# A layer with batch-normalised attention and a ternary feed-forward block: the feed-forward activations are split into f16 halves and transposed by DMA, in one stream with attention

## The chip, the cores and the metric

The kernel runs on one NeuronCore of a Trainium2 chip. The metric is the device time of one execution in microseconds (us), the median of several runs. TensorE is PE, VectorE is DVE, ScalarE is ACT, GpSimd is POOL, and SyncE, whose queue issues most of the DMAs, is SP.

## What is computed

The input x has 4 batches of 1024 tokens with 128 channels. The layer adds two branches to x:

```python
xn = layernorm(x)
out = x + attention(xn) + ffn(xn)

# attention: low-rank updates are added to the weights first
xa = xn @ Wm_attn.T                        # 128 -> 384
xa = (xa - mean) * rsqrt(var + eps) * gamma + beta   # mean, var over all 4096 tokens
q, k, v = split(xa)
att = softmax(causal(q @ k.T / sqrt(128)))
y = att @ v @ W_proj.T @ Wm_proj.T

# ffn: weights are rounded to -1, 0, 1
h = gelu(xn @ ternary(W_fc).T)             # 128 -> 512
h = (h - mean_h) * rsqrt(var_h + eps) * ln_w + ln_b  # over the 512
out = h @ ternary(W_proj).T                # 512 -> 128
```

## The kernel before

Tokens lie in 32 tiles of 128 (NT), four to a group (NG is 8). Every f32 value that goes into a large matmul is split into two f16 halves, a high one and the remainder, and the products of the halves are summed in PSUM.

Five programs, one per engine, run side by side. Each is a list written out by hand, and semaphores tie them together, so the order within an engine is fixed: whatever stands behind a waiting instruction waits too.

**Preparation.** Layer norm of x, transposes of the groups to xT_hi and xT_lo (`x_hi` on ACT, `x_low` on DVE), the ternary weights wq_fc and wq_pf, the Gram matrix of xn from which the batch statistics follow without a pass over xa, and `lnw_s` (L654), the scaled ln_w.

**Feed-forward, by groups.** For each of 8 groups: `ffn_up` on PE (four 512-column matmuls per two tiles), GELU on ACT into g_ring (L424), mean and variance on DVE (`f_stats`, L616 and L605), the power -1/2 on POOL (L312), a pass over g_ring that normalises it (three tiles on POOL, L316, one on ACT, L466), 16 f32 transposes on PE (L852), z_hi on ACT (L460) and z_lo on DVE (L660), which also multiply by ln_w, 32 matmuls of 128 columns against wq_pf on PE (`ffn_down`, L862 and L863), the result scaled on ACT (`f_scaled`, L472), and the addition to x_sb on POOL (`f_add`, L323). The steps of neighbouring groups overlap.

**Folding of the attention weights.** Beside it, POOL turns the batch sums into scales (bn columns, L338 to L348) and scaled weights (L351 to L354); PE then folds all of it into a query matrix, a value matrix and a bias row (L909 to L914). DVE finds the maxima, PE spreads them over the partitions (L919), DVE makes the scales (L696 to L710), and ACT and DVE split the matrices into halves. After this come the 8 query and value groups back to back, in three pairs of banks (`queries`, `values`, `q_high` L522, `u_high` L527, `q_low` L721, `u_low` L726), and POOL adds the bias row to x_sb (L369).

**Attention, by units.** A unit holds eight 128x128 blocks of the causal scores, of one or two query tiles (UNITS, 18 of them). For unit k: `scores` on PE; `row_max` on DVE (L745) and `nbias` (L748); `exps` on ACT writes the exponentials twice, as f16 high half into e_split and as f32 into e (L550); `e_low` on POOL (L384) subtracts to the low half; SP transposes each half with one DMA into eT (L246); `attend_values` on PE (L978 to L984) five units later (AHEAD); `finish` on DVE (L756, L763); SP stores one or two tiles per unit (L252). In SP's list the stores of unit k-5 follow the transposes of unit k. There are three buffers of e and e_split (E_BUFS) and five of eT (ET_BUFS).

## Time and profile before

| | us |
|---|---|
| median of 3 runs | 171.44 (170.85 to 172.3) |
| the profiled execution, whole | 169.76 |
| its span, first to last instruction | 168.0 |

| engine | busy, us | share of the span |
|---|---|---|
| PE | 139.0 | 83% |
| DVE | 130.1 | 77% |
| ACT | 122.2 | 73% |
| POOL | 107.9 | 64% |

The span is shorter than the execution, which also holds what lies ahead of the first instruction and behind the last. The busy times are sums over stages with different limits, so the shares alone don't say what bounds the kernel. In the timelines, two instructions of one engine may overlap in their records, as the next starts while the last drains; the distance of their starts is then the time that one takes of the engine. A wait for a semaphore ahead of an instruction is not busy time. The last query and value group ends at about 90 us, and the exponentials run from 94.02 us to 152.7 us.

### The profile page before, as it was taken

The numbers are of one execution on the slowest core, as the hardware profiler recorded it, in microseconds if no ns is written. First come the engines' busy times: TensorE is split into PE (matmuls) and PEld (weight loads), VectorE is DVE, ScalarE is ACT, GpSimd is POOL, SyncE is SP. The second block draws the span as 40 slices with busy tenths as digits, with TensorE's granted clock in tenths as the row PEclk, the third lists the DMA queues.
The fourth block names the chain that finished last, engine by engine and source line by source line (L and its number), as shares of the span: only waits on it lengthen the run. The fifth ranks groups of instructions, "written<-read, shape, count | busy, mean of one in ns | idle before, by whom it ended". The sixth has DMA issues, their size and how long they took to land.

```text
span 168.0 us, 3992 instructions
## 1 busy us (share of the span) xinstructions
PE 139.0 (83%) x1339; PEld 107.5 (64%) x1339; DVE 130.1 (77%) x370; ACT 122.2 (73%) x208; POOL 107.9 (64%) x129
## 2 busy tenths in 40 slices
PE   6596899999999999959995967999988598558571
PEld 6496765775866876948773635777755375346560
DVE  0999999699999999999895599999975459822221
ACT  3396987798989899896991799999476677753000
POOL 5688558537699999799960387878556375655000
PEclk9999999999999999999999999999999999955858
DMA  5990000000000000000000059999989888897783
GB/s 150 304 343 3 4 2 0 0 2 4 0 6 0 0 0 0 0 0 4 0 0 4 1 111 184 141 218 179 158 168 155 183 172 178 169 140 159 157 185 111
DMA packets 47200, 15.10 MB, mean 90 GB/s; under 512 B 38672, under 2 KB 46864, under 8 KB 47184
## 3 DMA queue, kind: packets, MB, share of 16 engines
q1 hardware_dynamic: 47104, 14.69, 45.9%
q8 instruction: 9, 0.15, 0.4%
q10 hardware_dynamic: 80, 0.20, 0.3%
q14 instruction: 7, 0.06, 0.1%
HBM read 3.35 MB, written 2.10 MB: 32 GB/s over the span
## 4 chain that ended last, share of the span: by engine, by line
PE 33%; DVE 22%; DMA 15%; ACT 11%; issue 10%; SPq 4%; POOL 2%; DVEq 0%; ACTq 0%; POOLq 0%
DMA eT<-e_split 13%; DVE z_lo L660 5%; DVE nmax L745 4%; ACT e L550 4%; PE banks L862 3%; PE banks L863 3%; SPq L252 2%; PE banks L787 2%; PE banks L984 2%; SPq L246 2%; PE banks L978 2%; DMA x_sb<-x_dram 2%; PE banks L852 2%; ACT e_split L550 2%; DVE fst L616 2%
## 5 line engine op out<-in xcount | busy, mean ns | idle before, releaser
L384 POOL TENSOR_TENSOR e_split<-e,e_split 128x1024 f16<-128x1024 f32 x18 | 38.3, 2128 | 21.1 <-ACT e L550 21.0
L550 ACT ACTIVATE e_split<-banks,nbias,amax 128x1024 f16<-128x1024 f32 (+7 forms) x32 | 25.3, 844 | 11.1 <-issue 6.6
L745 DVE TENSOR_REDUCE nmax<-banks 128x1 f32<-128x1024 f32 (+7 forms) x32 | 22.8, 749 | 9.5 <-PE banks L966 9.5
L978 PE MATMUL banks<-u_hi,eT 128*128 128x129 f16 x144 | 22.3, 237 | 7.6 <-DMA eT<-e_split 7.6
L550 ACT ACTIVATE e<-banks,nbias,amax 128x1024 f32<-128x1024 f32 (+7 forms) x32 | 25.4, 851 | 0.0
L660 DVE SCALAR_TENSOR_TENSOR z_lo<-banks,lnw_s,z_hi 128x512 f16<-128x512 f32 x32 | 21.8, 741 | 1.8 <-ACT z_hi L460 1.8
L963 PE MATMUL banks<-xT_hi,qT_hi 128*128 128x512 f16 (+3 forms) x48 | 15.7, 328 | 8.2 <-ACT e L550 6.1
L979 PE MATMUL banks<-u_lo,eT 128*128 128x128 f16 x144 | 22.5, 238 | 0.0
L978 PEld LDWEIGHTS banks<-u_hi,eT 128*128 128x128 f16 x144 | 15.3, 107 | 9.6 <-DVE x_sb L763 5.3
L460 ACT ACTIVATE z_hi<-banks,lnw_s 128x512 f16<-128x512 f32 x32 | 19.6, 716 | 1.6 <-PE banks L852 1.5
L616 DVE BATCH_NORM_STATS2 fst<-g_ring 128x6 f32<-128x512 f32 x32 | 20.3, 680 | 0.6 <-ACT g_ring L424 0.2
L316 POOL TENSOR_SCALAR g_ring<-g_ring,f_r 128x512 f32<-128x512 f32 x24 | 18.2, 772 | 0.8
L424 ACT ACTIVATE g_ring<-banks 128x512 f32<-128x512 f32 x32 | 17.8, 627 | 0.6 <-PE banks L799 0.6
L852 PE MATMUL banks<-ident,g_ring 128*128 128x128 f32 x128 | 15.6, 275 | 1.1 <-POOL g_ring L316 0.9
L862 PE MATMUL banks<-wq_pf,z_hi 128*128 128x128 f16 x128 | 15.7, 219 | 0.8 <-DVE z_lo L660 0.4
L984 PE MATMUL banks<-u_hi,eT 128*128 128x129 f16 x144 | 15.1, 239 | 1.0 <-DMA eT<-e_split 1.0
L756 DVE RECIPROCAL rinv<-banks 128x1 f32<-128x1 f32 x32 | 3.8, 154 | 15.4 <-PE banks L984 15.4
L863 PE MATMUL banks<-wq_pf,z_lo 128*128 128x128 f16 x128 | 15.7, 219 | 0.0
L964 PE MATMUL banks<-xT_lo,qT_hi 128*128 128x512 f16 (+3 forms) x48 | 15.6, 326 | 0.0
L965 PE MATMUL banks<-xT_hi,qT_lo 128*128 128x512 f16 (+3 forms) x48 | 15.4, 326 | 0.0
L979 PEld LDWEIGHTS banks<-u_lo,eT 128*128 128x128 f16 x144 | 15.4, 107 | 0.0
L852 PEld LDWEIGHTS banks<-ident,g_ring 128*128 128x128 f32 x128 | 13.9, 141 | 2.1 <-issue 1.0
(158 smaller groups left out, 354.5 us busy)
## 6 DMA issues: line engine op xcount, KB each, us to landing
out_dram<-x_sb SPq DMA_DIRECT2D x32, 64.0 KB, 1.7
x_sb<-x_dram SPq DMA_DIRECT2D x4, 256.0 KB, 4.5
x_sb<-x_dram SPq DMA_DIRECT2D x2, 512.0 KB, 6.9
w_sb<-w_dram SPq DMA_DIRECT2D x1, 775.0 KB, 8.2
eT<-e_split SPq DMA_TRANSPOSE x36, 3.3
w_sb<-w_dram SPq DMA_DIRECT2D x1, 256.0 KB, 5.1
lora_sb<-lora_dram ACTq DMA_DIRECT2D x1, 192.0 KB, 4.2
```

The lines of the kernel that those rows point to most:

```text
L384: nc.gpsimd.tensor_tensor(e_split[:, buf, 1, 0:width(k)], e32[:, buf, 0:width(k)], e_split[:, buf, 0, 0:width(k)], ALU.subtract).then_inc( ...
L460: nc.scalar.activation(z_hi[:, u, c, :], banks[:, ZT_BANKS[c], :], ACT.Copy, scale=lnw_s[:, c:c + 1]).then_inc(zhi_done, 1)
L550: last = nc.scalar.activation(to[:, P * first:P * (first + i + 1)], scores_of(k, first, i + 1), ACT.Exp, bias=nbias[:, k % S_BUFS, s:s + 1 ...
L616: seq.mark(nc.vector.bn_stats(fst[:, u, t, :], g_ring[:, u, t, :]))
L660: nc.vector.scalar_tensor_tensor(z_lo[:, u, c, :], banks[:, ZT_BANKS[c], :], lnw_s[:, c:c + 1], z_hi[:, u, c, :], ALU.mult, ALU.subtract). ...
L745: seq.mark(nc.vector.tensor_reduce(nmax[:, k % S_BUFS, s:s + 1], scores_of(k, first, i + 1), axis=AXX, op=ALU.max, negate=True))
L852: last = nc.tensor.transpose(banks[:, ZT_BANKS[c], tokens(t)], g_ring[:, u, t, tokens(c)], ident[:])
L862: mm(banks[:, 4, tokens(t)], z_hi[:, u, c, tokens(t)], wq_pf[:, c, :], start=(c == 0), stop=False)
L863: last = mm(banks[:, 4, tokens(t)], z_lo[:, u, c, tokens(t)], wq_pf[:, c, :], start=False, stop=(c == HC - 1))
L978: mm(to, eT[:, buf, 0, first + j, :], u_hi[:, n, 0:SUM_COL], start=(j == 0), stop=False)
L979: mm(to[:, 0:C], eT[:, buf, 0, first + j, :], u_lo[:, n, :], start=False, stop=False)
L984: last = mm(to, eT[:, buf, 1, first + j, :], u_hi[:, n, 0:SUM_COL], start=False, stop=(j == i))
```

## The change

The feed-forward block is cut into 16 units of two tiles (NF), which go through the same buffers and the same DMA transposes as the attention units; the two kinds form one stream of 34 units (NK), and each engine's main part becomes one loop over it.

- GELU writes into the f32 buffer e32, `g_high` on ACT copies both tiles (128x1024) to the f16 high half, and `split_low` on POOL subtracts to the low half. SP transposes both halves. The f32 transposes on PE, z_hi, z_lo, and the normalising pass go away.
- The layer norm is moved behind the product. ln_w is folded into the weights (`w_ln`), and their mean over the 512 rows is taken away (`w_centred`), so that the mean of the activations drops out; what remains is one factor per token, f_rs, which `inverse_std` makes on POOL for two units at once. The centred weights are no longer small integers and need two halves, w_hi and w_lo, so `ffn_down` has 24 matmuls of 128 columns for two tiles instead of 16.
- `ffn_finish` on DVE multiplies by f_rs and adds to x_sb straight from PSUM, in place of `f_scaled` on ACT and `f_add` on POOL.
- The folding of the attention weights stands at fixed places of the stream: POOL's scalars after its units 4 and 5, `folded_weights` on PE after index 7, `weight_maxima` and `maxima_across` after 8, `weight_scales` and `split_weights` after 9.
- The query and value groups follow indices 11 to 17, one each and two at 17, with one bank for queries and one for values instead of three each.
- POOL's `bias_add` moves to the even indices from 16 on, between the attention units.
- `nbias` takes log_es, a small tensor, in place of a constant, in a scalar_tensor_tensor instead of a tensor_scalar.

`folded_weights`, `weight_maxima`, `weight_scales`, `split_weights` and `norm_sums` are the old instructions put into functions; `attend_values`, `row_max`, `finish`, `transposed` and `store` only have their counts shifted by the 16 units in front.

```diff
-ZT_BANKS = [2, 3, 5, 6]
-QU_SLOTS = 3
-Q_BANKS, U_BANKS = [3, 0, 1], [5, 7, 2]
+UP_BANKS = 4
+Q_BANK, U_BANK = 4, 7
+QU_AFTER = {11: (0,), 12: (1,), 13: (2,), 14: (3,), 15: (4,), 16: (5,), 17: (6, 7)}
...
-            return P * sum(i + 1 for b, i in UNITS[k])
+            return 2 * H if k < NF else P * sum(i + 1 for b, i in UNITS[k - NF])
+        def up_bank(n):
+            return n % 2 if n < 8 else n % UP_BANKS
+        def down_bank(m):
+            return 6 if m % 2 == 0 else 5 if m < 13 else 7
...
+            def split_low(k):
+                buf = k % E_BUFS
+                if k >= E_BUFS:
+                    pool.wait_ge(eT_lo_in[(k - E_BUFS) % ET_BUFS], landed(k - E_BUFS))
+                if k < NF:
+                    pool.wait_ge(ehi_done, k + 1)
+                else:
+                    pool.wait_ge(exp_done, k - NF + 1)
+                nc.gpsimd.tensor_tensor(e_split[:, buf, 1, 0:width(k)], e32[:, buf, 0:width(k)], e_split[:, buf, 0, 0:width(k)],
+                                        ALU.subtract).then_inc(elo_done, 1)
+            def inverse_std(g):
+                at = slice(GT * g, GT * (g + 1))
+                pool.wait_ge(fmv_done, GT * (g + 1))
+                seq.link(nc.gpsimd.tensor_scalar(f_arg[:, at], f_mv[:, at, 1], LN_EPS, None, ALU.add))
+                seq.link(nc.gpsimd.tensor_tensor(f_r[:, at], f_arg[:, at], neg_half[:, 0:GT], ALU.pow))
+                nc.gpsimd.tensor_scalar(f_rs[:, at], f_r[:, at], ffn_scale[:, 0:1], None, ALU.mult).then_inc(fr_done, 1)
...
+            for k in range(NK):
+                split_low(k)
+                if k < NF and k % 2 == 1:
+                    inverse_std(k // 2)
+                if k == 0:
+                    pool.wait_ge(wq_pf_done, 1)
+                    pool.wait_ge(lnw_done, 1)
+                    for c in range(HC):
+                        nc.gpsimd.tensor_scalar(w_ln[:, c, :], wq_pf[:, c, :], lnw_s[:, c:c + 1], None, ALU.mult).then_inc(wln_done, 1)
+                if k == 2:
+                    pool.wait_ge(wcentred_done, 1)
+                    pool.wait_ge(whi_done, 1)
+                    nc.gpsimd.tensor_tensor(w_lo[:], w_centred[:], w_hi[:], ALU.subtract).then_inc(wlo_done, 1)
+                if k == 3:
...
                     nc.gpsimd.tensor_copy(lnb_bc[:], lnb_c.unsqueeze(2).broadcast_to([P, HC, P])).then_inc(lnb_done, 1)
...
                     nc.gpsimd.tensor_copy(wq_pf32[:], wq_pf[:]).then_inc(pf32_done, 1)
...
+                if k == 4:
                     pool.wait_ge(bn_sums, 4)
                     seq.link(nc.gpsimd.tensor_tensor(bn[:, 2, :], bn[:, 1, :], bn[:, 1, :], ALU.mult))
                     seq.link(nc.gpsimd.tensor_tensor(bn[:, 3, :], bn[:, 0, :], bn[:, 2, :], ALU.subtract))
                     seq.link(nc.gpsimd.tensor_scalar(bn[:, 4, :], bn[:, 3, :], 0.0, BN_EPS, ALU.max, ALU.add))
                     seq.mark(nc.gpsimd.tensor_tensor(bn[:, 5, :], bn[:, 4, :], neg_half[:, 0:3], ALU.pow))
...
+                    seq.settle()
                     seq.link(nc.gpsimd.tensor_tensor(bn[:, 6, :], gamma_c, bn[:, 5, :], ALU.mult))
                     seq.link(nc.gpsimd.tensor_tensor(bn[:, 7, :], bn[:, 1, :], bn[:, 6, :], ALU.mult))
                     seq.link(nc.gpsimd.tensor_tensor(bn[:, 8, :], beta_c, bn[:, 7, :], ALU.subtract))
                     seq.mark(nc.gpsimd.tensor_tensor(bn[:, 9, 0:1], bn[:, 6, 0:1], bn[:, 6, 1:2], ALU.mult))
                     nc.gpsimd.tensor_tensor(bn[:, 10, 0:1], bn[:, 8, 0:1], bn[:, 6, 1:2], ALU.mult).then_inc(bn_w, 1)
-                if g == 4:
+                if k == 5:
                     seq.settle()
                     nc.gpsimd.tensor_scalar(wq_scaled[:], wm[:, 0, :], bn[:, 9, 0:1], None, ALU.mult).then_inc(bn_w, 1)
-                if g == 5:
                     nc.gpsimd.tensor_scalar(wv_scaled[:], wm[:, 2, :], bn[:, 6, 2:3], None, ALU.mult).then_inc(bn_w, 1)
                     nc.gpsimd.tensor_copy(bv_bc[:], bn[:, 8, 2:3].broadcast_to([P, P])).then_inc(bn_w, 1)
-                if g >= 3:
...
+            def gelu(n):
...
+                act.wait_ge(h_done, n + 1)
                 if t == 0:
...
-                nc.scalar.activation(g_ring[:, u, t, :], banks[:, t % 2, :], ACT.Gelu, scale=1.0 / XS).then_inc(gelu_done, 1)
+                    wait(act, elo_done, m + 1 - E_BUFS)
+                    wait(act, fst_done, 2 * (m + 1 - E_BUFS))
+                nc.scalar.activation(e32[:, m % E_BUFS, H * t:H * (t + 1)], banks[:, up_bank(n), :], ACT.Gelu,
+                                     scale=1.0 / XS).then_inc(gelu_done, 1)
+            def g_high(m):
+                act.wait_ge(gelu_done, 2 * (m + 1))
+                if m >= E_BUFS:
+                    act.wait_ge(eT_hi_in[(m - E_BUFS) % ET_BUFS], landed(m - E_BUFS))
+                nc.scalar.activation(e_split[:, m % E_BUFS, 0, :], e32[:, m % E_BUFS, :], ACT.Copy).then_inc(ehi_done, 1)
...
-            gelu(0, 0, 0)
-            gelu(0, 0, 1)
+            gelu(0)
+            gelu(1)
             ln_norm(6)
-            gelu(0, 0, 2)
-            gelu(0, 0, 3)
+            g_high(0)
             x_hi(5)
+            gelu(2)
+            gelu(3)
             ln_norm(7)
             x_hi(6)
-            gelu(1, 1, 0)
...
+            def exps(a):
+                k, buf = NF + a, (NF + a) % E_BUFS
+                act.wait_ge(nb_done, a + 1)
+                act.wait_ge(eT_hi_in[(k - E_BUFS) % ET_BUFS], landed(k - E_BUFS))
+                act.wait_ge(elo_done, k + 1 - E_BUFS)
+                act.wait_ge(fst_done, 2 * min(k + 1 - E_BUFS, NF))
...
+            for k in range(4, NK):
+                if k < NF:
+                    gelu(2 * k)
+                    gelu(2 * k + 1)
+                    g_high(k)
+                else:
+                    exps(k - NF)
+                if k == 4:
+                    combined_weights()
+                if k == 9:
+                    split_weights()
+                if k == NF - 1:
+                    nc.scalar.activation(table_out[:, 1:2], table_in[:], ACT.Exp).then_inc(table_ready, 1)
+                for g in QU_AFTER.get(k, ()):
+                    q_high(g)
+                    u_high(g)
...
+            def f_stats(m):
+                for t in range(2):
+                    n = 2 * m + t
...
+                    dve.wait_ge(gelu_done, n + 1)
...
+            def ffn_finish(m):
+                dve.wait_ge(used_done, m + 1)
+                dve.wait_ge(fr_done, m // 2 + 1)
+                for t in range(2):
+                    n, lo = 2 * m + t, C * t
+                    nc.vector.scalar_tensor_tensor(x_sb[:, n, :], banks[:, down_bank(m), lo:lo + C], f_rs[:, n:n + 1], x_sb[:, n, :],
+                                                   ALU.mult, ALU.add).then_inc(ffin_done, 1)
...
-                nc.vector.tensor_scalar(nbias[:, k % S_BUFS, 0:n], nmax[:, k % S_BUFS, 0:n], amax[:, 8:9], math.log(ES),
-                                        ALU.mult, ALU.add).then_inc(nb_done, 1)
+                nc.vector.scalar_tensor_tensor(nbias[:, k % S_BUFS, 0:n], nmax[:, k % S_BUFS, 0:n], amax[:, 8:9], log_es[:, 0:n],
+                                               ALU.mult, ALU.add).then_inc(nb_done, 1)
...
+            for k in range(4, NK + AHEAD):
+                if k < NF:
+                    f_stats(k)
+                elif k < NK:
+                    row_max(k - NF)
+                if k == 4:
+                    norm_sums()
+                if k >= NF + AHEAD:
+                    finish(k - NF - AHEAD)
+                elif k >= AHEAD:
+                    ffn_finish(k - AHEAD)
+                if k == 8:
+                    weight_maxima()
+                if k == 9:
+                    weight_scales()
+                for g in QU_AFTER.get(k, ()):
+                    q_low(g)
+                    u_low(g)
...
-            def z_transposes(g, u):
-                pe.wait_ge(z_pool, 3 * (g + 1))
-                pe.wait_ge(z_act, g + 1)
-                for c in range(HC):
-                    wait(pe, zlo_done, HC * (g - 1) + c + 1)
-                    for t in range(GT):
...
+            def ffn_down(m):
+                buf = m % ET_BUFS
+                wait(pe, ffin_done, 2 * (m - 1))
+                if m == 13:
+                    pe.wait_ge(ulo_done, NG)
+                pe.wait_ge(eT_hi_in[buf], landed(m))
+                for t in range(2):
+                    to = banks[:, down_bank(m), C * t:C * (t + 1)]
+                    for c in range(HC):
+                        mm(to, eT[:, buf, 0, HC * t + c, :], w_hi[:, c, :], start=(c == 0), stop=False)
+                        mm(to, eT[:, buf, 0, HC * t + c, :], w_lo[:, c, :], start=False, stop=False)
                     if t == 0:
-                        pe.wait_ge(zlo_done, HC * (g + 1))
...
                     for c in range(HC):
-                        mm(banks[:, 4, tokens(t)], z_hi[:, u, c, tokens(t)], wq_pf[:, c, :], start=(c == 0), stop=False)
...
+            pe.wait_ge(wln_done, HC)
+            for c in range(HC):
+                last = mm(banks[:, 2, 0:C], ones[:], w_ln[:, c, :], start=(c == 0), stop=(c == HC - 1))
+            last.then_inc(wsum_done, 1)
...
+            pe.wait_ge(whi_done, 1)
+            pe.wait_ge(wlo_done, 1)
+            def folded_weights():
...
+                pe.wait_ge(bn_w, 4)
+                pe.wait_ge(two_done, 1)
+                pe.wait_ge(pf32_done, 1)
+                pe.wait_ge(lnb_done, 1)
...
+                last.then_inc(m_mm, 1)
+            def maxima_across():
+                pe.wait_ge(m_spread, 2)
+                pe.wait_ge(bn_sums, 4)
+                mm(banks[:, 4, 0:2 * P], ones[:], m_diag[:].rearrange("p j n -> p (j n)"), start=True, stop=True).then_inc(m_all, 1)
...
+            def queries(g):
+                xs, to = tokens(GT * g, GT), banks[:, Q_BANK, :]
+                pe.wait_ge(m_split, 3)
+                pe.wait_ge(bias_done, GT + 2)
+                wait(pe, qlo_done, g)
...
             def scores(k):
                 wait(pe, exp_done, k + 1 - S_BUFS)
+                pe.wait_ge(gelu_done, min(NT, NT - 2 + 2 * k))
                 if k == 2:
-                    pe.wait_ge(fout_done, NG)
+                    pe.wait_ge(ffin_done, 2 * 12)
+                pe.wait_ge(qlo_done, max(QT * b + i for b, i in UNITS[k]) // GT + 1 if k < 2 else NG)
...
+            for k in range(4, NK + AHEAD):
+                if k < NF:
+                    ffn_up(2 * k, 2 * k + 1)
+                elif k < NK:
+                    if k == NF:
+                        pe.wait_ge(consts, 8)
+                    scores(k - NF)
+                if k >= NF + AHEAD:
+                    attend_values(k - NF - AHEAD)
+                elif k >= AHEAD:
+                    ffn_down(k - AHEAD)
+                if k == 7:
+                    folded_weights()
+                if k == 8:
+                    maxima_across()
+                for g in QU_AFTER.get(k, ()):
+                    queries(g)
+                    values(g)
```


## Rows read from the trace of the kernel before

**Rows 1.** Busy time by stretch; us, busy (x instructions) per engine, PE clock, DMA, GB/s.

```profile
32.00:50.00 18.00, 17.27 (x166) 13.16 (x165) 17.21 (x45) 17.05 (x32) 12.50 (x25) 1.00 0.01 1
...
145.00:150.00 5.00, 2.04 (x24) 1.63 (x24) 2.21 (x10) 2.79 (x4) 3.30 (x2) 0.77 1.01 142
...
150.00:155.00 5.00, 4.06 (x36) 3.50 (x36) 0.84 (x4) 2.30 (x2) 3.07 (x2) 0.54 0.85 173
```

**Rows 2.** The timeline of SP in attention; start, duration (us), engine, line, operation.

```profile
123.17 2.62 SPq L246 DMA_TRANSPOSE eT<-e_split  x2
...
125.84 1.06 SPq L252 DMA_DIRECT2D out_dram<-x_sb  x2
```

**Rows 3.** The groups by line, DVE; busy us, mean ns, idle before.

```profile
L748 DVE TENSOR_SCALAR nbias<-nmax,amax 128x2 f32<-128x2 f32 (+1 forms) x18 | 14.4, 802 | 0.6
...
L763 DVE SCALAR_TENSOR_TENSOR x_sb<-banks,rinv,x_sb 128x128 f32<-128x128 f32 x32 | 9.9, 347 | 0.6
```

**Rows 4.** The timeline of ACT, feed-forward stage to attention.

```profile
63.84 1.10 ACT L424 ACTIVATE g_ring<-banks 128x512 f32<-128x512 f32 x2
...
65.37 0.86 ACT L466 ACTIVATE g_ring<-g_ring,f_r 128x512 f32<-128x512 f32 x1
...
66.08 1.12 ACT L424 ACTIVATE g_ring<-banks 128x512 f32<-128x512 f32 x2
...
67.22 1.28 ACT L487 ACT_TABLE_LOAD   x1
...
86.33 0.69 ACT L522 ACTIVATE qT_hi<-banks,amax 128x512 f32 x1
...
87.64 0.69 ACT L522 ACTIVATE qT_hi<-banks,amax 128x512 f32 x1
...
94.02 1.20 ACT L550 ACTIVATE e_split<-banks,nbias,amax 128x1024 f16<-128x1024 f32 x1
...
95.11 1.21 ACT L550 ACTIVATE e<-banks,nbias,amax 128x1024 f32<-128x1024 f32 x1
...
96.43 1.45 ACT L550 ACTIVATE e_split<-banks,nbias,amax 128x896 f16<-128x896 f32 x2
...
99.10 1.46 ACT L550 ACTIVATE e_split<-banks,nbias,amax 128x768 f16<-128x768 f32 x2
```

**Rows 5.** The timeline of DVE.

```profile
26.52 0.46 DVE L654 TENSOR_SCALAR lnw_s<-w_sb,ffn_scale 128x4 f32<-128x4 f32 x1
...
91.64 1.22 DVE L745 TENSOR_REDUCE nmax<-banks 128x1 f32<-128x1024 f32 x1 [1.80 <-PE banks L966]
...
99.76 1.69 DVE L748 TENSOR_SCALAR nbias<-nmax,amax 128x2 f32<-128x2 f32 x1
...
116.33 0.21 DVE L748 TENSOR_SCALAR nbias<-nmax,amax 128x1 f32<-128x1 f32 x1
```

**Rows 6.** The timeline of POOL.

```profile
28.41 0.61 POOL L330 COPY lnb_bc<-w_sb 128x512 f32<-128x512 f32 x1
...
48.74 0.20 POOL L344 TENSOR_TENSOR bn<-w_sb,bn 128x3 f32<-128x3 f32 x1
...
49.86 1.28 POOL L323 TENSOR_TENSOR x_sb<-x_sb,f_out 128x512 f32<-128x512 f32 x1
...
60.70 0.61 POOL L353 TENSOR_SCALAR wv_scaled<-wm,bn 128x128 f32<-128x128 f32 x1
...
63.20 1.04 POOL L312 TENSOR_TENSOR f_r<-f_arg,neg_half 128x4 f32<-128x4 f32 x1 [0.40 <-DVE f_arg L608]
...
99.30 2.13 POOL L384 TENSOR_TENSOR e_split<-e,e_split 128x1024 f16<-128x1024 f32 x1 [0.78 <-ACT e L550]
```

**Rows 7.** The timeline of PE.

```profile
66.71 0.44 PE L909 MATMUL banks<-wm,wq_scaled 128*128 128x128 f32 x2
...
68.55 1.91 PE L852 MATMUL banks<-ident,g_ring 128*128 128x128 f32 x16
...
132.64 0.63 PE L984 MATMUL banks<-u_hi,eT 128*128 128x129 f16 x8
```

481 lines of the change are left out of this document (148 added, 333 removed).

## The prediction

> **What bounds the kernel now.** I read the busy time by stretch first. The reader is to see that the feed-forward stage has no single bound: from 32 to 50 us PE, DVE and ACT are all busy some 17.2 of 18 us, and POOL 12.50 [rows 1]. A change that moves work there pays only if it relieves ACT and DVE and does not fill POOL, and only if the order of the queues lets the relief through.
>
> Next come the two parts of attention. In the first, ACT sets the pace: the high halves of units 1 and 2 start at 96.43 and 99.10, so a unit takes 2.67 us [rows 4]. In the second, from about 114 us, SP does: it issues two transposes in 2.62 us and two stores in 1.06 us [rows 2], with gaps of 0.1 us some 3.85 us per unit, and nothing in that stretch lets it wait for long. Thirteen units run at that pace, then one landing, the last products and a store end the kernel. The change touches neither the transposes nor the stores of attention. So I take everything from the start of unit 2's exponentials (99.10, [rows 4]) to the end of the span (168.0) as a block of 68.9 us and ask when that block starts afterwards.
>
> **What the change does to the work.** ACT loses four z_hi copies and one z_norm and one f_out per four tiles, and gains two copies to f16 of 128x1024. Price of such a copy, which the trace lacks: the exponentials of 128x1024 are 1.09 us apart (94.02 to 95.11), but read PSUM; the one pass over 128x512 that reads SBUF takes 0.71 us of ACT (65.37 to 66.08), so twice that is 1.42 [rows 4]. Between 1.09 and 1.42 I take 1.25, nearer to neither. With two GELUs in 1.10 [rows 4] a feed-forward unit costs ACT 2.35 us, against about 3 now. DVE loses z_lo and gains two sums of 128x128 at 0.35 [rows 3], which leaves it under ACT. POOL loses the normalising pass and gains, per unit, a subtraction over 128x1024 at 2.13 us [rows 6], and per two units an inverse standard deviation: a small operation, the power at 1.04 and another small one at 0.20, 1.65 with gaps [rows 6]. That is 2.96 us per unit before anything else. SP needs 2.62 per unit [rows 2], so it is hidden. The data moved, 524 KB per unit, take 3.0 us at the 173 GB/s and 3.7 at the 142 GB/s of [rows 1]; ACT and POOL will be no quicker on average, so the transfers are hidden too. The landing latency costs nothing while three buffers lie between.
>
> **First part: POOL's queue up to the folded weights.** POOL's list is strictly ordered. It starts with w_ln, which waits for lnw_s: ready at 26.98 now [rows 5], about 27.9 after, as ACT puts g_high(0) (1.25) ahead of the copy that DVE's x_low(6) needs, less some slack. Then, until the last operand of folded_weights:
> four w_ln at 0.61 = 2.4; five subtractions (units 1 to 5) at 2.13 = 10.7; three inverse deviations at 1.65 = 5.0; w_lo, like the 128x512 sum, 1.28; the two copies of 128x512 at 0.61 = 1.2; the batch-norm scalars: five in 1.12 (48.74 to 49.86), three more at 0.28, a power at 1.04 = 3.0; the scaled weights at 0.61, 0.61 and about 0.3 = 1.5 [rows 6]. Sum 25.1, so the operands stand at 53.0. PE has placed folded_weights behind unit 7's products and ahead of unit 8's, so PE stands from about 46 us and ACT's unit 8 behind it.
>
> **Second part: the chain through the weights.** Eight matmuls of 128 columns take 0.63 with the latency of one, 0.055 each [rows 7]; so four of 512 columns are 0.86 and 24 of 128 are 1.32. In order: folded_weights 1.85 (66.71 to 68.55, [rows 7]); up(8) 0.86; down(3) 1.32; finish(3) 0.6; maxima and diagonals 1.0; maxima_across 0.4; up(9) 0.86; down(4) 1.32; finish(4) 0.6; scales 1.1; ACT's split of the weights 1.1 (the last three are estimates from 128x128-sized rows such as the 0.35 of [rows 3], some eight short operations). Sum 11.0: ACT is free for unit 10 at 64.0. POOL is at the same place by then (k 6 to 9 cost it 12.2), so this is no accident of one queue.
>
> **Third part: ACT through the query and value groups.** A group costs ACT 1.31 us (86.33 to 87.64, [rows 4]). Unit 10: 2.35. Units 11 to 15 with a group each: 5 x 3.66 = 18.3. Table 1.5 [rows 4]. Stand at 86.2. Now the order costs: row_max(0) comes on DVE after u_low(4), so ACT waits for 0.65 of u_low (taken as half of ACT's 1.31), 1.22 of row_max [rows 5] and 0.2 of nbias, 2.1 us. Exponentials of unit 0: 2.2 [rows 4]; group 5: 1.31; the same wait again 2.1; unit 1: 2.67. Stand at 96.5. Groups 6 and 7 share one bank for queries and one for values: copy 0.65, DVE 0.7, PE 0.65, copy 0.65, DVE 0.7 = 3.4 (each again half of 1.31, rounded). Only then may scores(2) start: 24 x 0.055 and the mask = 1.4, and row_max with nbias 1.5. Unit 2's exponentials start at 102.8. To this I add friction: in units 11 to 15 PE needs 0.86 + 1.32 + 1.3 = 3.5, DVE 3.4 and ACT 3.66 us, three engines within 7% and in one another's order. That costs 0 to 0.7 us per unit, as a handoff between engines is about 0.1; I take 0.15, 0.8 in all. So 103.6, 4.5 later than 99.10.
>
> **PE's clock.** Where PE was busy 2.04 of 5 us, the next stretch shows a granted clock of 0.54, so mostly 1.2 GHz instead of 2.4 [rows 1]. PE standing before folded_weights from about 46 to 53 is idler than that. PE's pieces in the second part are 6.6 us at full clock; at the lower level they cost up to 6.6 more, at no fall 0. I take 1.8, as the work that follows is dense. The Trainium skill (TensorE: Matmul & The Clock Gate, Part 1) gives the same two levels and says that an idle array falls to the lower one; by it alone the whole 6.6 would be due if the lower level lasted to the end of the chain, and the time would be 4.8 us more than mine.
>
> **A stall that goes.** nbias of 128x2 on DVE means 0.80 us [rows 3]; the one at 99.76 took 1.69 and ended at 101.45, just as POOL's subtraction ended (99.30 + 2.13) [rows 5, 6]. The new form takes a tensor instead of a constant. I cost its gain at nothing, because ACT in the first part and SP in the second cover it; were the cover gone, it is at most (0.80 - 0.21) x 18 = 10.6 us, 0.21 being the form of one column, which did not wait at 116.33 [rows 3, 5].
>
> **Sum.** 168.0 + 4.5 + 1.8 = 174.3 us of span. The profiled execution took 169.76 for its 168.0, and the median of the runs, 171.44, is 1.7 above it, so 174.3 of span stands for 177.7 us. POOL's eight bias sums of 1.28 [rows 6] move into attention: 2.13 + 0.64 = 2.77 per unit against ACT's 2.67, some 0.1 per unit over the three units that ACT paces, which I leave out.
>
> **Rivals.**
> (a) No change. PE's clock holds, the copy costs 1.09 (six units of 0.16, 1.0 off), friction is nil (0.8 off), and since PE and DVE have less to do than ACT they run ahead and half of the waits of 2.1, 2.1 and 2.9 before units 0, 1 and 2 is hidden (3.5 off): 4.5 - 5.3 = 0.8 earlier, 170.6 us. For it: each is a bound that no row excludes. Against: all must hold, and the waits follow from the written order, u_low(4) ahead of row_max(0).
> (b) Faster. The second part of attention is paced not by SP but by the loop through the stalled nbias; the new form frees it. All 18 stalls on the path would be 10.6 us off, 167.1 us; it turns the sign of the change from 6.3 us on. For it: the stalls are in the rows. Against: SP's pairs of 2.62 and 1.06 fill the period, and fewer than 18 units lie in that part. The Trainium skill (GPSIMD Engine Reference, Key points) says that GpSimd contends for SBUF also with a DVE instruction that has two SBUF inputs, as the new nbias has; by it the stall stays and the time is that of the forecast. No row shows such an input beside a subtraction.
> (c) The lower clock lasts through the second part and unit 11, where PE would need 7.0 instead of 3.66 us: 4.5 + 6.6 + 3.4 = 14.5 later, 185.9 us. Against: from unit 11 on PE is busy 3.5 of 3.66 us, and the row of the fall has it at 2.04 of 5 us [rows 1].
>
> **Chances.** The forecast has 0.54 (its own range 174 to 182: the clock at 0 or 6.6, the copy and the friction at their ends), (c) 0.09, other slower cases, such as late landings, 0.06; (a) 0.17; (b), or a POOL list or a chain that is shorter than summed by over 7 us, 0.14. About 1% is what a measurement of this kernel can tell from no change. The range of 169.5 to 183.5 takes in (a) and the forecast and leaves out most of (b) and the worse of (c). Faster 0.14, same 0.17, slower 0.69.
>
> **What would show it.** Right: unit 2's exponentials start near 104 to 105; POOL ends bv_bc near 53 and stands little from 28 on; PE has a gap before folded_weights with a granted clock below 1 in it or behind it; ACT waits for nbias before units 0, 1 and 2; the period in the second part stays 3.85. Wrong: unit 2's exponentials before 99; a period under 3.6 in the second part (then (b)); transposes that ACT's copies wait for in the feed-forward units; or a PE at 1.2 GHz still in units 11 to 15 (then (c)).

## The result, and the profile after

| | before | after |
|---|---|---|
| median of the runs, us | 171.87 (170.85 to 172.91, 4 runs) | 180.69 (179.48 to 182.04, 4 runs) |
| ratio | | 1.057, 95% interval 1.050 to 1.064 |
| profiled execution, its span, mean granted clock | 169.76, 168.0, 0.959 | 180.11, 177.7, 0.917 |

The kernel is 5.7% slower. Some executions of every kernel are slower than the rest by 1 to 2% for no reason that lies in the kernel: the ratios leave them out, the medians don't, and the profiles of groups_early, one_store and bias_early are of such executions, so of these only steps between instants are read. Busy times after are 133.9 us on PE, 110.4 on DVE, 109.2 on ACT and 119.2 on POOL. The forecast was 177.7 us in a range of 169.5 to 183.5. Its first GELU starts 0.67 us later than in the profile of before (20.20 against 19.53); in the variants of it below, whose lists are the same up to there, it starts between 19.41 and 20.90, so a difference of under a microsecond between two single instants may be chance.

By stretch, profile of after (columns as in [rows 1]):

```profile
46.00:52.00 6.00, 0.00 (x0) 0.00 (x0) 1.43 (x6) 0.96 (x1) 5.50 (x12) 0.78 0.62 117
52.00:58.00 6.00, 5.35 (x37) 4.82 (x38) 0.52 (x1) 1.11 (x3) 5.92 (x6) 0.65 0.58 110
64.00:70.00 6.00, 6.00 (x66) 4.77 (x64) 4.01 (x18) 3.42 (x10) 3.70 (x4) 0.80 0.47 90
90.00:100.00 10.00, 4.78 (x60) 3.55 (x57) 4.59 (x12) 6.90 (x10) 3.96 (x3) 1.00 0.54 106
100.00:110.00 10.00, 8.87 (x88) 6.53 (x89) 6.37 (x14) 4.50 (x8) 1.51 (x1) 0.83 0.21 40
```

Where before all of PE, DVE and ACT were busy up to 50 us [rows 1], PE now does nothing from 46 to 52, runs at a granted clock of 0.65 in the next stretch, and is busy for less than half of 90 to 100. In the first stretch POOL is the one engine that stays busy. Its timeline, then that of PE:

```profile
27.96 2.35 POOL L357 TENSOR_SCALAR w_ln<-wq_pf,lnw_s 128x128 f32<-128x128 f16 x4 [2.23 <-DVE lnw_s L623]
...
52.30 0.29 POOL L385 COPY bv_bc<-bn 128x128 f32<-128x128 f32 x1
...
59.17 2.12 POOL L330 TENSOR_TENSOR e_split<-e,e_split 128x1024 f16<-128x1024 f32 x1 [0.67 <-ACT e_split L438]
```

```profile
52.65 0.80 PE L853 MATMUL banks<-wm,wq_scaled 128*128 128x128 f32 x2 [7.58 <-POOL bv_bc L385]
...
56.22 0.38 PE L762 MATMUL banks<-wq_fc,xT_hi 128*128 128x512 f16 x1
...
61.67 0.70 PE L865 MATMUL banks<-m_diag,ones 128*128 128x256 f32 x2 [3.08 <-DVE m_diag L653]
```

POOL waits for no other engine from 27.96 to 57, and bv_bc ends at 52.6. PE has stood 7.58 us for it, and its folded weights take 3.57 us up to the next matmul (52.65 to 56.22) where they took 1.84 (66.71 to 68.55, [rows 7]). ACT and DVE in the same stretch and at the start of attention:

```profile
56.85 1.08 ACT L430 ACTIVATE e<-banks 128x512 f32<-128x512 f32 x2 [9.89 <-PE banks L763]
...
62.84 1.10 ACT L430 ACTIVATE e<-banks 128x512 f32<-128x512 f32 x2 [3.81 <-PE banks L763]
...
67.58 0.37 ACT L491 ACTIVATE m_hi<-banks,amax 128x128 f16<-128x128 f32 x1 [2.55 <-DVE amax L664]
...
68.72 1.12 ACT L430 ACTIVATE e<-banks 128x512 f32<-128x512 f32 x2
...
90.62 1.21 ACT L515 ACTIVATE e_split<-banks,nbias,amax 128x1024 f16<-128x1024 f32 x1 [2.32 <-DVE nbias L700]
...
96.46 1.45 ACT L515 ACTIVATE e_split<-banks,nbias,amax 128x896 f16<-128x896 f32 x2 [2.48 <-DVE nbias L700]
...
107.10 1.45 ACT L515 ACTIVATE e_split<-banks,nbias,amax 128x768 f16<-128x768 f32 x2 [2.99 <-DVE nbias L700]
```

```profile
57.48 1.29 DVE L583 BATCH_NORM_STATS2 fst<-e 128x6 f32<-128x512 f32 x2 [10.05 <-ACT e L430]
...
59.92 1.69 DVE L653 TENSOR_SCALAR m_diag<-ident,amax 128x128 f32<-128x128 f32 x2
```

ACT stands 9.89 us before unit 8's GELU and DVE 10.05 us behind it. m_diag takes 1.69 us: it ends at 61.61, with POOL's subtraction (59.17 + 2.12 = 61.29). From unit 0 to unit 1 of attention ACT needs 5.84 us and from 1 to 2 10.64, where it needed 2.41 and 2.67 [rows 4].

SP in the second part of attention, the answer to [rows 2]:

```profile
132.78 2.63 SPq L258 DMA_TRANSPOSE eT<-e_split  x2
135.46 1.06 SPq L264 DMA_DIRECT2D out_dram<-x_sb  x2
```

The pair of transposes, the pair of stores and the gaps make 3.83 us (132.78 to 136.61), as before.

### The profile page after: what moved, and what is told of

Its sections match the earlier page's. It is cut to its first block, busy times and chain, and to the rows that moved or that the text cites. A ratio compares the mean times of both kernels' runs of the same rounds, so it can differ in the third digit from the quotient of the medians.

```text
span 177.7 us, 3808 instructions
## 1 busy us (share of the span) xinstructions
PE 133.9 (75%) x1347; PEld 103.9 (58%) x1347; DVE 110.4 (62%) x347; ACT 109.2 (61%) x177; POOL 119.2 (67%) x127
## 3 DMA queue, kind: packets, MB, share of 16 engines
HBM read 3.35 MB, written 2.10 MB: 31 GB/s over the span
## 4 chain that ended last, share of the span: by engine, by line
PE 30%; DVE 15%; DMA 15%; ACT 13%; issue 9%; POOL 9%; SPq 6%; ACTq 0%; POOLq 0%; DVEq 0%
DMA eT<-e_split 13%; SPq L258 4%; PE banks L924 4%; POOL e_split L330 4%; ACT e L430 3%; PE banks L918 3%; ACT e L515 3%; PE banks L919 3%; PE banks L899 3%; PE banks L901 2%; PE banks L900 2%; ACT qT_hi L499 2%; DMA x_sb<-x_dram 2%; DVE qT_lo L682 2%; DVE ln_st L566 2%
## 5 line engine op out<-in xcount | busy, mean ns | idle before, releaser
L330 POOL TENSOR_TENSOR e_split<-e,e_split 128x1024 f16<-128x1024 f32 x34 | 72.1, 2127 | 34.4 <-ACT e L515 27.4
L583 DVE BATCH_NORM_STATS2 fst<-e 128x6 f32<-128x512 f32 x32 | 20.4, 681 | 14.3 <-ACT e L430 14.3
L430 ACT ACTIVATE e<-banks 128x512 f32<-128x512 f32 x32 | 17.3, 596 | 15.6 <-PE banks L763 15.6
L819 PE MATMUL banks<-w_hi,eT 128*128 128x128 f16 x128 | 18.5, 225 | 0.0
L820 PE MATMUL banks<-w_lo,eT 128*128 128x128 f16 x128 | 18.5, 225 | 0.0
L438 ACT ACTIVATE e_split<-e 128x1024 f16<-128x1024 f32 x16 | 16.9, 1055 | 0.4
L762 PE MATMUL banks<-wq_fc,xT_hi 128*128 128x512 f16 x32 | 12.4, 387 | 3.5 <-POOL w_lo L362 3.5
L819 PEld LDWEIGHTS banks<-w_hi,eT 128*128 128x128 f16 x128 | 12.9, 101 | 1.8 <-DVE x_sb L595 0.3
L708 DVE RECIPROCAL rinv<-banks 128x1 f32<-128x1 f32 x32 | 3.8, 155 | 16.1 <-PE banks L924 15.8
L820 PEld LDWEIGHTS banks<-w_lo,eT 128*128 128x128 f16 x128 | 13.0, 101 | 1.2
L416 ACT ACTIVATE xn_ring<-x_sb,ln_nb,ln_r 128x128 f32<-128x128 f32 x21 | 8.9, 485 | 7.3 <-POOL ln_nb L298 7.3
```

What stands on the lines that cost most here:

```text
L330: nc.gpsimd.tensor_tensor(e_split[:, buf, 1, 0:width(k)], e32[:, buf, 0:width(k)], e_split[:, buf, 0, 0:width(k)], ALU.subtract).then_inc( ...
L430: nc.scalar.activation(e32[:, m % E_BUFS, H * t:H * (t + 1)], banks[:, up_bank(n), :], ACT.Gelu, scale=1.0 / XS).then_inc(gelu_done, 1)
L583: nc.vector.bn_stats(fst[:, n, :], e32[:, m % E_BUFS, H * t:H * (t + 1)]).then_inc(fst_done, 1)
L819: mm(to, eT[:, buf, 0, HC * t + c, :], w_hi[:, c, :], start=(c == 0), stop=False)
L820: mm(to, eT[:, buf, 0, HC * t + c, :], w_lo[:, c, :], start=False, stop=False)
```

## Experiments

All ratios are to the kernel before on the same chip. After stands at 1.057. The kernels were timed on several chips, on which the median of the kernel before was 170.1 to 171.9 us, so a gain or loss between two variants is given here as the difference of their ratios, at 171 us. Theories in short: order (the lists lock each other), work (POOL's 34 subtractions and the transposes fill the time whatever the order), clock, nbias, and SP's list as the pace of the second part.

**order_bn**, on the kernel after:

```diff
             for k in range(NK):
+                if k == 4:
+                    pool.wait_ge(bn_sums, 4)
...
+                if k == 5:
+                    seq.settle()
...
                 split_low(k)
-                if k == 4:
...
-                if k == 5:
```

> The kernel after, with two blocks of GpSimd's list moved: the batch-norm chain stands ahead of the split of unit 4, and wq_scaled, wv_scaled and bv_bc ahead of that of unit 5. The work is the same. Order theory (what the change costs is the order of the lists: bv_bc ends at 52.6 and TensorE stands 7.6 us for it): bv_bc ends near 48.8, TensorE waits about 3.7 us, and the exponentials of unit 2 start 3 to 4 us earlier than 107.1; time 176.5 to 178 against 180.7. Work theory (GpSimd has no idle time from 28 to 57, so the splits that were pushed back hold ScalarE by the same amount): ScalarE waits for the splits of units 4 to 6 instead, time within 1 us of 180.7. Clock theory (TensorE's slow matmuls after its stand are the loss): with a stand of 3.7 us the folded weights still take about 3.5 us; gain as in the order theory or less.

Measured: 176.41 us, ratio 1.037 (1.030 to 1.045), 3.4 us faster than after, a shade under the 176.5 to 178 expected.

On ACT:

```profile
52.18 1.08 ACT L430 ACTIVATE e<-banks 128x512 f32<-128x512 f32 x2 [3.36 <-PE banks L763]
...
84.25 1.20 ACT L515 ACTIVATE e_split<-banks,nbias,amax 128x1024 f16<-128x1024 f32 x1 [2.32 <-DVE nbias L700]
...
101.83 1.45 ACT L515 ACTIVATE e_split<-banks,nbias,amax 128x768 f16<-128x768 f32 x2 [4.08 <-DVE nbias L700]
```

Bv_bc ends at 48.0, PE stands 3.74 us, and unit 8's GELU comes at 52.18. The exponentials of units 0 and 2 start 6.4 and 5.3 us earlier (0.8 of it stands already at the first GELU, 19.41), more than expected, but the span is only 3.7 shorter: the block behind unit 2 grew from 70.6 to 72.2. The folded weights take 3.04 us (48.04 to 51.08) behind the shorter stand, at a granted clock of 0.58 from 48 to 52; the clock theory had 3.5. ACT waits 2.50 us for POOL's subtraction before unit 7; that is the part the work theory foresaw, and it is small.

**fold_later**:

```diff
-                if k == 7:
-                    folded_weights()
                 if k == 8:
+                    folded_weights()
                     maxima_across()
```

> The kernel after, with folded_weights moved on TensorE from the end of index 7 to the end of index 8, behind the up matmuls of unit 8. GpSimd's list is as it is. Order theory: the GELU of unit 8 starts near 49.5 to 50 (when the split of unit 5 is done) and not at 56.85, ScalarE's 9.9 us of idle time shrink to 3 or less at that place but some of it comes back before unit 9, whose up matmuls now stand behind the folded weights; the statistics of unit 8 no longer hold VectorE's weight_maxima, so the bias copies end 2 to 4 us earlier than 68.9, and the exponentials of unit 2 are 2 to 4 us earlier: 176.5 to 178.5. Work theory: no more than 1 us. Clock theory: TensorE stands from 46 to 52.6 all the same, folded weights 3.5 us.

Measured: 176.05 us, 1.034 (1.025 to 1.044), 3.9 us faster than after and just under the 176.5 to 178.5 expected. POOL is as before (bv_bc ends at 52.3).

```profile
49.19 1.09 ACT L430 ACTIVATE e<-banks 128x512 f32<-128x512 f32 x2 [2.56 <-POOL e_split L330]
...
58.21 1.09 ACT L430 ACTIVATE e<-banks 128x512 f32<-128x512 f32 x2 [6.85 <-PE banks L763]
...
61.92 0.37 ACT L491 ACTIVATE m_hi<-banks,amax 128x128 f16<-128x128 f32 x1 [1.54 <-DVE amax L664]
...
84.97 1.20 ACT L515 ACTIVATE e_split<-banks,nbias,amax 128x1024 f16<-128x1024 f32 x1 [2.32 <-DVE nbias L700]
```

Unit 8 starts at 49.19; 6.85 of the 9.89 us come back before unit 9, but the weights are split at 61.92 and not at 67.58. So the place of one group of matmuls in PE's list is worth 3.9 us with all work unchanged; part of it is that m_diag, at 56.51, no longer meets POOL's subtraction and takes 0.48 us instead of 1.69. These two runs bear out the order theory against the work theory for this stretch.

**warm_fold**:

```diff
             def folded_weights():
+                pe.wait_ge(two_done, 1)
+                for _ in range(110):
+                    mm(banks[:, 7, 385:511], xT_hi[:, 0:P], wq_fc[:, 0:126], start=True, stop=True)
                 pe.wait_ge(bn_w, 4)
```

> The kernel after, with 110 extra matmuls of 126 columns (f16, into columns of bank 7 that are free by then) on TensorE ahead of its wait for bv_bc; their results are not used. They fill most of the 7.6 us in which it stood. Clock theory: the granted clock stays near 1 through the folded weights, which take 1.9 us and not 3.55, and the stretch up to the scales keeps it: the chain ends 1.6 to 3 us earlier, 177.5 to 179. Order theory: 1.7 us at most, by the folded weights alone. If neither: the clock does not answer to such matmuls, or the extra ones run past 52.6 (at the slow rate 110 of them take 11.7 us) and push the chain back by up to 4 us.

Measured: 180.62 us, 1.063 (1.054 to 1.072), no gain. PE, then DVE and POOL:

```profile
52.35 0.49 PE L856 MATMUL banks<-wm,wq_scaled 128*128 128x128 f32 x2 [1.46 <-POOL bv_bc L385]
...
54.24 0.38 PE L762 MATMUL banks<-wq_fc,xT_hi 128*128 128x512 f16 x1
...
60.44 1.22 PE L868 MATMUL banks<-m_diag,ones 128*128 128x256 f32 x2 [3.84 <-DVE m_diag L653]
61.46 0.63 PE L762 MATMUL banks<-wq_fc,xT_hi 128*128 128x512 f16 x1
```

```profile
57.94 2.45 DVE L653 TENSOR_SCALAR m_diag<-ident,amax 128x128 f32<-128x128 f32 x2
```

```profile
58.18 2.12 POOL L330 TENSOR_TENSOR e_split<-e,e_split 128x1024 f16<-128x1024 f32 x1
```

The extra matmuls did hold the clock: it is 1.00 from 52 to 56, where it was 0.50 in after, the folded weights take 1.89 us (52.35 to 54.24), and unit 8's GELU starts at 54.87, 2 us earlier. Then m_diag, now at 57.94, falls into POOL's next subtraction and takes 2.45 us instead of 1.69, PE stands 3.84 us for it, and now it is up(9), the up matmuls of unit 9, that runs at the lower level (0.42 us from matmul to matmul, twice the 0.21 at full clock). Unit 9's GELU starts at 62.55 against 62.84. A slower PE was a term of this stretch but taking it away bought nothing, as the next wait in the loop took its place.

**groups_early**:

```diff
-QU_AFTER = {11: (0,), 12: (1,), 13: (2,), 14: (3,), 15: (4,), 16: (5,), 17: (6, 7)}
+QU_AFTER = {10: (0,), 11: (1,), 12: (2,), 13: (3,), 14: (4, 5), 15: (6, 7)}
```

> The kernel after, with the query and value groups all inside the feed-forward units: groups 0 to 3 behind units 10 to 13, 4 and 5 behind 14, 6 and 7 behind 15, none between attention units. Same work. Order theory: ScalarE's waits for nbias before the first three attention units (2.3, 2.5, and 3.0 with 1.9 for groups 6 and 7) come down to about one of 2 to 3 us plus about 1 us for the second group at indices 14 and 15, so the exponentials of unit 2 start near 102 to 104 and not at 107.1: 175 to 178. Work theory: the work between the GELU of unit 10 and the exponentials of unit 2 bounds that stretch and only changes its order, time within 1 us of 180.7.

Measured: 178.65 us, 1.048 (1.040 to 1.057); the interval overlaps that of after, so a gain is not shown. The expectation of 175 to 178 missed. The step from unit 0 to 1 is 4.63 and from 1 to 2 2.67, as hoped, but exponentials of unit 0 start at 100.83: two groups in one index share one bank for queries and one for values, so the GELUs of unit 15 came 5.99 us behind those of unit 14 (83.61 to 89.60), and units 15 to 0 another 11.2. What was saved in attention was spent ahead of it.

**before_nbias**, on the kernel before, the one part of the change alone (lines of before: nbias in row_max):

```diff
-nc.vector.tensor_scalar(nbias[...], nmax[...], amax[:, 8:9], math.log(ES), ALU.mult, ALU.add)
+nc.vector.scalar_tensor_tensor(nbias[...], nmax[...], amax[:, 8:9], log_es[:, 0:n], ALU.mult, ALU.add)
```

> The kernel before with one part of the change alone: nbias by a scalar_tensor_tensor with a tile of ln(16) in place of the tensor_scalar (802 ns mean before against 219 at the least after). Nbias theory as predicted (the wait is not on the path, since SP's list paces the second part and ScalarE the first): ratio 0.99 to 1.01, and if VectorE's two-input form also stands still while GpSimd works, its mean stays above 400 ns. Rival (the stall of nbias is on the path in at least the units where ScalarE waits for it): up to 3.5 us faster, 167 to 168. Rival with the other sign (the two-input form stalls where the one-column tensor_scalar did not): up to 2 us slower.

**after_nbias_old** is the reverse edit on the kernel after.

> The kernel after with nbias as it was, a tensor_scalar of one or two columns. As predicted: within 1% of 180.7, since the period of the second part is SP's 3.83 us and nothing there waits for VectorE longer than before. If the stall of the two-input form is what added 1.7 us behind the exponentials of unit 2: 1 to 2 us faster. If the new form saves what it was made for: 1 to 4 us slower.

Measured: before_nbias 171.04 us, 1.001 (0.997 to 1.005); after_nbias_old 181.36 us, 1.057 (1.049 to 1.065) against 1.057 of after. Neither form is seen to be worth anything: the intervals leave room for 0.5% on the kernel before and for some 1% on the kernel after. The groups by form (busy us, mean ns), of before_nbias and of after; the old form of two and one columns means 511 and 214 ns in after_nbias_old:

```profile
L750 DVE SCALAR_TENSOR_TENSOR nbias<-nmax,amax,log_es 128x2 f32<-128x2 f32 x14 | 8.9, 638 | 0.5
...
L750 DVE SCALAR_TENSOR_TENSOR nbias<-nmax,amax,log_es 128x1 f32<-128x1 f32 x4 | 2.0, 491 | 0.1
```

```profile
L700 DVE SCALAR_TENSOR_TENSOR nbias<-nmax,amax,log_es 128x2 f32<-128x2 f32 x14 | 6.3, 450 | 0.5
...
L700 DVE SCALAR_TENSOR_TENSOR nbias<-nmax,amax,log_es 128x1 f32<-128x1 f32 x4 | 1.9, 469 | 0.1
```

With one column the new form is the worse one: 491 and 469 ns against 214 of the old. With two columns both stall, by how much depends on where POOL's subtraction stands. The stall stayed, as the Trainium skill has it (GPSIMD Engine Reference, Key points: GpSimd contends for SBUF also with a VectorE instruction of two SBUF inputs); the trace agrees, with 469 ns for a form that takes 219 alone.

**one_store**, on the kernel after, and **before_one_store**, the same on the kernel before:

```diff
-                for s, (b, i) in enumerate(UNITS[k]):
-                    sp.wait_ge(fin_done, TILES_BEFORE[k] + s + 1)
-                    sp.dma_start(out_v[:, QT * b + i:QT * b + i + 1, :], x_sb[...]).then_inc(out_done, 16)
+                tiles = sorted(QT * b + i for b, i in UNITS[k])
+                rows = slice(tiles[0], tiles[-1] + 1, max(tiles[-1] - tiles[0], 1))
+                sp.wait_ge(fin_done, TILES_BEFORE[k + 1])
+                sp.dma_start(out_v[:, rows, :], x_sb[:, rows, :]).then_inc(out_done, 16)
```

> The kernel after with one DMA for the two output tiles of an attention unit (18 issues on SP's queue in place of 32). If SP's list paces the second part (two transposes 2.61 us, two stores 1.06, gaps 0.17: 3.84 a unit), the period falls to about 3.3 to 3.4 and the stretch from the first store to the last pair of transposes, 44.7 us, by 5 to 6 us, the eleven stores of the end by 1 to 2 more: 174 to 176. If the transfers themselves pace it (the queue of the transposes is busy for 70% of the engines' span) or TensorE (9.8 of 10 us busy at 110 to 120): less than 1.5 us.

> The kernel before with one DMA for the two output tiles of an attention unit, as in one_store. If SP's list paced the second part of the kernel before too (the step on which the prediction's unchanged block of 68.9 us rests; the period there is 3.85), the period falls to 3.3 to 3.4 and the time by 5 to 6 us, to 164.5 to 166, as much as in the kernel after (6 us), so that the change costs as much with short stores as with long ones. If something else stood right beside SP (VectorE's nbias with its stall, 802 ns mean; ScalarE 2.9 us a unit): 1 to 3 us only.

Measured: one_store 174.66 us, 1.018 (1.009 to 1.026), 6.8 us faster than after; before_one_store 164.33 us, 0.962 (0.955 to 0.970), 6.5 us faster than before (164.5 to 166 expected). SP in one_store, then in before_one_store:

```profile
144.53 2.61 SPq L258 DMA_TRANSPOSE eT<-e_split  x2
147.20 0.57 SPq L265 DMA_DIRECT2D out_dram<-x_sb  x1
147.86 1.23 SPq L258 DMA_TRANSPOSE eT<-e_split  x1
```

```profile
136.74 0.57 SPq L253 DMA_DIRECT2D out_dram<-x_sb  x1
...
140.07 0.57 SPq L253 DMA_DIRECT2D out_dram<-x_sb  x1
```

One issue for two tiles takes 0.57 us, as one for one tile did, and the period falls from 3.83 to 3.33 us in both kernels. SP's list was the pace of the second part in both; transfers, ACT and DVE's nbias had room for at least the 0.5 us a unit that SP gave back. The change left this bound alone, and so could gain nothing there.

**bias_early**, on the kernel after:

```diff
+BADD_AFTER = {11: (0, 1), 12: (2,), 14: (3,), 16: (4,), 17: (5,), 19: (6,), 21: (7,)}
...
-                if NF <= k < NF + 2 * NG and k % 2 == 0:
-                    bias_add((k - NF) // 2)
+                for g in BADD_AFTER.get(k, ()):
+                    bias_add(g)
```

> The kernel after with GpSimd's eight additions of the bias (1.27 us each) moved from behind attention units 0, 2, .. 14 to behind units 11, 12, 14, 16, 17, 19 and 21 of the stream, where GpSimd had idle time (11 us in front of attention unit 2). If they are what made the stretch behind the exponentials of unit 2 70.6 us and not 68.9: 1 to 2.5 us faster, with no wait of ScalarE for nbias near 113.4. If SP's list alone counts there: within 0.5 us. If they hold the splits of the units before: up to 1 us slower.

Measured: 182.82 us, 1.056 (1.047 to 1.065): no gain. But this doesn't clear the bias sums. In the kernel after, POOL, DVE and ACT before attention unit 4:

```profile
112.11 1.26 POOL L345 TENSOR_TENSOR x_sb<-x_sb,bias 128x512 f32<-128x512 f32 x1
...
112.34 1.05 DVE L700 SCALAR_TENSOR_TENSOR nbias<-nmax,amax,log_es 128x2 f32<-128x2 f32 x1
...
113.43 1.45 ACT L515 ACTIVATE e_split<-banks,nbias,amax 128x512 f16<-128x512 f32 x2 [0.80 <-DVE nbias L700]
```

nbias takes 1.05 us where it can take 0.22 and ends at 113.39, just as the bias sum ends (112.11 + 1.26 = 113.37), and ACT stands 0.80 us for it. In bias_early this wait is gone from unit 4, but the sum moved to behind index 19 (119.09, 1.27 us) meets the nbias of unit 5 (119.32, 1.06 us), and ACT stands 0.81 us there. So the edit moved the stall and did not remove it.

**two_orders_store** is order_bn, fold_later and one_store together.

> The kernel after with order_bn, fold_later and one_store together. Order theory: the two moves of order overlap only in part (each alone brought the exponentials of unit 0 from 90.6 to 84.3 and 85.0), together to 81 to 83; TensorE stands 3.7 us for bv_bc but ScalarE's unit 8 no longer waits for it. With the 6 us of one_store: 167 to 170, about the kernel before. Work theory (splits on GpSimd and ScalarE, no idle time left there): not under 170.5, no more than order_bn and one_store alone give together (176.4 - 6.0).

Measured: 169.79 us, 0.994 (0.990 to 0.998). The time alone decides between neither theory: it lies in the 167 to 170 of the order theory, and 0.7 us under the 170.5 of the work theory. By the ratios, order_bn and one_store together would give 0.998, so that fold_later adds some 0.6 us to them; my 81 to 83 for unit 0 missed (87.71, with a first GELU at 20.90).

```profile
58.31 1.22 PE L866 MATMUL banks<-m_diag,ones 128*128 128x256 f32 x2 [6.04 <-DVE m_diag L654]
```

```profile
60.42 0.60 ACT L431 ACTIVATE e<-banks 128x512 f32<-128x512 f32 x1 [5.89 <-PE banks L764]
```

PE no longer waits for bv_bc (0.41 us), but stands 6.04 us for m_diag with up(9) behind it, and ACT 5.89 us for up(9); m_diag takes 2.83 us (55.43 to 58.26) against POOL's subtraction. The two moves take away the same loss.

**two_orders_store_groups** adds one line:

```diff
+QU_AFTER = {10 + g: (g,) for g in range(NG)}
```

> The same with one query and value group behind each of units 10 to 17, so none has to go twice through the one pair of banks behind attention unit 1. Order theory: the step from the exponentials of unit 1 to those of unit 2, 10.6 to 11.7 us, loses the second group (3.1 to 3.4 us, of it 1.3 come back behind unit 10), so 1.5 to 2.5 us faster than without it: 165.5 to 168.5. Rival, as groups_early made it look: a group costs about the same wherever it stands, and the gain is under 0.7 us.

Measured: 170.52 us, 1.001 (0.997 to 1.005): no gain, the rival held. The step from unit 1 to 2 did fall, from 11.50 to 8.84 us, but one more group stands ahead of unit 0.

**copies_first**, on two_orders_store_groups:

```diff
-                else:
-                    exps(k - NF)
...
                 for g in QU_AFTER.get(k, ()):
                     q_high(g)
                     u_high(g)
+                if k >= NF:
+                    exps(k - NF)
```

> two_orders_store_groups with one change on ScalarE: in the indices that hold an attention unit and a group (16 and 17), the copies qT_hi and u_hi of the group stand ahead of the exponentials and not behind them. Loop theory: in these indices the two lists of VectorE and ScalarE lock each other (row maxima of unit a, exponentials of a, copies of the group, qT_lo, only then the maxima of a + 1), which makes the step 5.84 us where before it is 2.4 to 2.7; with the copies ahead, qT_lo and u_lo run beside the exponentials, the step from unit 0 to 1 falls to about 4.4 and that from unit 1 to 2 from 8.84 to 4 to 5 us, so the exponentials of unit 2 start 4 to 6 us earlier than 102.8 and the time is 165 to 167. Group theory (a group costs its 1.3 us on each engine and the clock after TensorE's stand the rest): under 1.5 us faster. Work theory: none of it, 170.5.

Measured: 166.10 us, 0.967 (0.961 to 0.973), 5.7 us below two_orders_store_groups by the ratios, 4.4 by the medians. ACT in two_orders_store_groups, then in copies_first, and DVE in both:

```profile
88.14 1.20 ACT L516 ACTIVATE e_split<-banks,nbias,amax 128x1024 f16<-128x1024 f32 x1 [2.32 <-DVE nbias L701]
...
90.33 0.69 ACT L500 ACTIVATE qT_hi<-banks,amax 128x512 f16<-128x512 f32 x1
...
93.98 1.44 ACT L516 ACTIVATE e_split<-banks,nbias,amax 128x896 f16<-128x896 f32 x2 [2.48 <-DVE nbias L701]
...
102.82 1.45 ACT L516 ACTIVATE e_split<-banks,nbias,amax 128x768 f16<-128x768 f32 x2 [4.99 <-DVE nbias L701]
```

```profile
89.08 1.20 ACT L516 ACTIVATE e_split<-banks,nbias,amax 128x1024 f16<-128x1024 f32 x1
...
93.70 1.45 ACT L516 ACTIVATE e_split<-banks,nbias,amax 128x896 f16<-128x896 f32 x2 [0.44 <-DVE nbias L701]
...
99.19 1.45 ACT L516 ACTIVATE e_split<-banks,nbias,amax 128x768 f16<-128x768 f32 x2 [2.70 <-DVE nbias L701]
```

```profile
91.05 0.75 DVE L683 SCALAR_TENSOR_TENSOR qT_lo<-banks,amax,qT_hi 128x512 f16<-128x512 f32 x1 [2.42 <-ACT qT_hi L500]
```

```profile
89.02 0.74 DVE L683 SCALAR_TENSOR_TENSOR qT_lo<-banks,amax,qT_hi 128x512 f16<-128x512 f32 x1
...
91.59 2.08 DVE L701 SCALAR_TENSOR_TENSOR nbias<-nmax,amax,log_es 128x2 f32<-128x2 f32 x1
```

With the copies behind the exponentials, DVE sits 2.42 us in qT_lo for a copy that stands behind exponentials which wait for DVE's own nbias; the maxima of the next unit stand behind qT_lo. With the copies ahead, qT_lo follows nbias at once, the step from unit 0 to 1 is 4.62 us (in spite of an nbias of 2.08) and from 1 to 2 5.49, and unit 2 starts 3.6 us earlier. The loop theory holds, in the time (165 to 167) too; its 4 to 5 us for the step to unit 2 and its 4 to 6 us for the start of unit 2 were missed narrowly. The work theory (170.5, whatever the order) is refuted.

## Why the prediction came out as it did

The direction and the range were right, and of the mechanism POOL's list, the stand of PE and ACT behind it, the waits for nbias and SP's pace in the second part. The time was 3.0 us short, and one step of the sum failed, the chain through the weights. By its own steps:

| step | predicted | measured | difference |
|---|---|---|---|
| POOL's list up to bv_bc | ends 53.0 | 52.6 | -0.4 |
| chain, to ACT free for unit 10 | 11.0 us | 52.6 to 68.7, 16.1 | +5.1 |
| ACT, units 10 to 15, five groups, table | 22.2 | 68.7 to 88.3, 19.6 | -2.6 |
| waits, units 0 and 1, groups 5 to 7, start of unit 2 | 16.6 | 88.3 to 107.1, 18.8 | +2.2 |
| friction and clock, as terms apart | 2.6 | within the rows above | -2.6 |
| start of unit 2's exponentials | 105.4 | 107.1 | +1.7 |
| block behind it | 68.9 | 70.6 | +1.7 |
| span | 174.3 | 177.7 | +3.4 |

That unit 2 starts within 1.7 us of the forecast is in part luck. The chain with the clock term of 1.8 came out 3.3 us too short (12.8 against 16.1), and the stretch of ACT with its friction of 0.8 came out 3.4 us too long (23.0 against 19.6); the two errors have nothing to do with each other and cancel. The conversion from the span to the median gave back another 0.4 of the 3.4.

- **POOL's list** was priced nearly to the point, and that PE and ACT would stand behind it was the cause of the first loss; order_bn and fold_later show that by giving back 3.4 and 3.9 us each. They are two handles on one loss.
- **The chain of 11.0** is the step that failed. Three parts of it: folded_weights at 3.57 and not 1.85 (+1.7); from their end to m_diag's 5.4 instead of 3.8, as DVE reaches the maxima only behind the GELUs and statistics of unit 8 (0.4), and m_diag then stalls until POOL's subtraction ends, 1.69 us for the 0.48 that it takes in the kernel before (1.2); from m_diag to the scales 5.9 instead of 4.3, mostly at a clock that fell a second time: down(4), the products of unit 4, takes 2.56 us (63.10 to 65.66) and not 1.32 (+1.6). The sum followed PE's list and left out what DVE has ahead of the maxima, unit 8's GELUs and statistics, and the stall by POOL, which [rows 3] showed for nbias. The Trainium skill (SBUF — State Buffer, Who interferes with whom) says of a tensor_scalar between SBUF tiles that it can take the pair of ports it shares with GpSimd, and that the one that comes second then stands until the other's instruction has ended; the trace agrees, as m_diag ends at 61.61 behind the 61.29 of POOL's subtraction, and at 60.39 behind 60.30 in warm_fold. By that rule, read against each DVE operation of the chain, 1.2 us of the missing 1.6 could have been foreseen.
- **The clock** was put at 1.8. The slower matmuls are 1.7 us in folded_weights, 1.2 in down(4) and 1.2 in group 7 (matmuls of 512 columns 0.42 us apart instead of 0.21, of 128 0.107 instead of 0.055), 4.1 in all. That the Trainium skill (TensorE: Matmul & The Clock Gate, Part 1) lets an idle array fall to the lower level agrees with the 0.65 granted behind the stand of 7.6 us. But warm_fold shows that slower matmuls and lost time are different things: without them in folded_weights the kernel was no faster. Rival (c), a low clock through unit 11, did not come.
- **g_high and the group** were both too dear. Units 11 to 14, each with a group, take 3.10, 3.13, 3.13 and 3.35 us (starts at 70.84 to 83.55), not 3.66. The copy was put at 1.25 and takes ACT 0.96 from start to start (69.88 to 70.84; mean duration 1.06), below even the lower bound of 1.09; a group was put at 1.31 and takes 1.04 (72.90 to 73.94). The friction of 0.15 per unit is seen in the last of them only.
- **The waits before units 0 and 1**, 2.1 each, measured 2.32 and 2.48; groups 6 and 7 and the start of unit 2, 6.3 predicted from the first copy of group 6, took 8.0 (99.12 to 107.10), mostly by the clock after PE's stand of 4.85 us. That the waits come from the written order, the reason given, is what copies_first shows: one swap on ACT is worth 4.4 to 5.7 us.
- **The unchanged block.** Its ground, SP's list as pace at 3.85 us, is shown by one_store and before_one_store. Its size was not: 68.9 before, 70.6 after, and in the profiles of the variants with two stores between 70.0 (groups_early) and 72.2 (order_bn). From the start of unit 2 to the first store it is 15.22 us before and 16.26 after; it is 15.2 to 15.5 in the two variants of before and 15.9 to 17.5 in all those of after, so this 1.0 is hardly chance; 0.80 of it is the wait for the nbias of unit 4 that ends with a bias sum of POOL. The prediction saw the eight sums move into attention and left them out, as 0.1 us per unit of POOL's time; what it missed is that such a sum also holds a small instruction of DVE. The rest of the block is 53.7 us before and 54.3 after, but 54.6 in before_nbias, a kernel that takes the same time as before, so these 0.7 may be chance. order_bn has 55.9 there and so gives back 1.6 us of its earlier start, behind the first store and not ahead of it; 1.0 of it lies behind the last transposes, where fold_later and after_nbias_old lose 1.3 and 1.6 as well. Why stays open.
- **Rival (b)**, a loop through nbias instead of SP, is refuted by both nbias runs and both store runs. Rival (a) needed the waits hidden by PE and DVE running ahead. The lists do not let them.

So of the 8.8 us some 7 are order and not work: with four reorderings of the same work and one store a unit the new scheme runs in 166.1 us, beside 164.3 for the kernel before with one store a unit, and 1.8 is left by the medians, 0.8 by the ratios (0.967 against 0.962, intervals that overlap). Both beat the two kernels of this case. The new scheme is not shown to be better than the old one, only nearly as good once its lists are mended, and no reordering of the old one was tried.

## What to carry to other kernels

When work moves to an engine with a strictly ordered list, sum that list up to each operand that another engine waits for, and do the same for the list of every engine in the chain, with what stands ahead of each link; the chain summed along PE alone came out at 11.0 us, 12.8 with its clock term, for 16.1. Where two engines serve each other twice within one index (maxima and exponentials, copy and remainder), put the step that needs nothing from the other ahead of the one that waits. And look at the bound that the change leaves alone: here an issue list on SP was worth 6 to 7 us to either kernel for a few lines.

## What the runs showed of the hardware that was not expected

- A DMA issue for two separated output tiles takes SP 0.57 us, as for one; two issues took 1.06.
- A slowed stretch of matmuls can be brought to full clock by unused ones ahead of it (1.89 instead of 3.57 us, at a granted clock of 1.00 instead of 0.50), and behind the next stand of 3.84 us it is at 0.50 again.
- A DVE tensor_scalar over 128x128 in SBUF stalls like nbias does: m_diag, two of them, took 0.48 us in before and fold_later and 1.03, 1.69, 2.45 and 2.83 us in order_bn, after, warm_fold and two_orders_store_groups, depending on where POOL's subtraction stood. A POOL sum of 1.26 us did the same to an nbias of two columns (1.05 us instead of 0.22). A tensor_scalar of one column never did (214 ns mean), the two-input form of one column did (469 and 491).
- ACT's copy of 128x1024 from SBUF to f16 takes 1.06 us, 0.96 from start to start, where its exponentials of the same size from PSUM take 1.20 and 1.09 [rows 4].
